# Half of the input loads of a masked Gram kernel are issued from GpSimd's software queue

### Which function is being tuned?

```python
def _L0_rec_ref(x, W):
    F = x.shape[1]
    mask = jnp.triu(jnp.ones((F, F), dtype=x.dtype), k=1)
    gram = jnp.einsum('bfd,bgd->bfg', x, x)
    logit = jnp.einsum('bfg,fg->b', gram, W * mask)
    return logit[:, None]
```

### What was edited?

SyncE loads the even groups alone, as before in two loads of eight triples each. The odd groups are loaded by GpSimd, each in one load of sixteen triples that counts on the first of the slot's two semaphores. GpSimd issues the loads of groups 1, 3 and 5 after it has built the masks, and each later one right after it has halved the group that was in the slot, so that SyncE's wait for VectorE is replaced by the wait that GpSimd's halving has. GpSimd's hardware loop over the groups is written out. TensorE waits once for an odd group, and as before twice for an even one.

```diff
@@ -122,10 +122,10 @@
                       .then_inc(x_loaded[slot][k], 16)
 
 
-            for g in range(GROUPS):
+            for g in range(0, GROUPS, 2):
                 if g >= RING:
                     sp.wait_ge(multiplied, (g - RING + 1) * STEPS)
-                load(g % RING, g // 2, g % 2)
+                load(g % RING, g // 2, 0)
             for i, (a, b) in enumerate(ENDS):
                 b = min(b, END)
                 sp.dma_start(x_end[:, a:b, :], x_triples[:, GROUPS * G + a:GROUPS * G + b, :])\
@@ -145,6 +145,12 @@
 
         @block.gpsimd
         def _(pool):
+            def load(g):
+                first_row = (g // 2 * TURN + 1) * LANES
+                rows = x_rows[first_row:first_row + TURN * LANES, :]
+                pool.dma_start(x_ring[:, g % RING, :, :],
+                               rows.rearrange("(g p) d -> p g d", p=2 * LANES)[0:ALL_LANES, :, :])\
+                    .then_inc(x_loaded[g % RING][0], 16)
 
             pool.memset(mask[:, :], 1.0).then_inc(mask_filled, 1)
             pool.memset(batch_ones[:, :], 1.0).then_inc(ones_filled, 1)
@@ -162,20 +168,19 @@
             pool.wait_ge(ones_filled, 2)
             pool.affine_select(out=batch_ones[:, :], in_=batch_ones[:, :], compare_op=ALU.is_gt, fill=0.0,
                                base=F, pattern=[[F, K]], channel_multiplier=-1).then_inc(ones_ready, 1)
+            for g in range(1, RING, 2):
+                load(g)
 
             def halve(prods):
 
                 return nc.gpsimd.tensor_tensor(prods[:, :, 0:D // 2], prods[:, :, 0:D // 2], prods[:, :, D // 2:D],
                                                ALU.add)
 
-            for g in range(FIRST):
+            for g in range(GROUPS):
                 pool.wait_ge(multiplied, (g + 1) * STEPS)
                 halve(products[:, g % PRODS, ON_ACT:G, :]).then_inc(halved, 1)
-            with pool.Fori(0, ROUNDS) as r:
-                for i in range(RING):
-                    g = FIRST + i
-                    pool.wait_ge(multiplied, (r * RING + g + 1) * STEPS)
-                    halve(products[:, g % PRODS, ON_ACT:G, :]).then_inc(halved, 1)
+                if g % 2 == 1 and g + RING < GROUPS:
+                    load(g + RING)
 
             for i in SHARED[:-1]:
                 a, b = ENDS[i][0] + END_ON_ACT[i], ENDS[i][1]
@@ -191,7 +196,7 @@
             def group(g):
                 for a, b in HEADS:
                     step = g * STEPS + a // STEP
-                    if a % STEP == 0:
+                    if a % STEP == 0 and (a == 0 or g % 2 == 0):
                         pe.wait_ge(x_loaded[g % RING][a // STEP], 16 * (g // RING + 1))
                     if a % STEP == 0 and step >= BUFS:
 
```

### What did one profiled run look like?

How to read it: one execution, slowest core, us unless ns; L and a number is a source line. 1 busy time by engine, 2 the same in 40 slices (tenths; PEclk the granted TensorE clock), 3 DMA queues, 4 the chain that set the end, 5 groups by cost and what they waited for, 6 DMA issues and landing times.

```text
span 167.6 us, 2555 instructions
## 1 busy us (share of the span) xinstructions
PE 157.5 (94%) x376; PEld 62.7 (37%) x376; DVE 127.9 (76%) x136; ACT 118.4 (71%) x767; POOL 50.1 (30%) x55
## 2 busy tenths in 40 slices
PE   7699999999799999999999999999999999999860
PEld 7444444434233343333333334433334333333320
DVE  0068788887678888778888778888878888877792
ACT  3066788867857876677777677788677878668662
POOL 3013223422222343222343222234322234322230
PEclk9999999999999999999999999999999999999997
DMA  4999999999999999999999999999999999999700
GB/s 132 290 290 290 290 291 290 290 290 291 292 272 296 289 292 288 291 288 292 288 290 290 292 286 286 288 291 290 290 290 290 288 290 290 292 291 286 139 0 2
DMA packets 89560, 44.81 MB, mean 267 GB/s; under 512 B 2257, under 2 KB 89553, under 8 KB 89553
## 3 DMA queue, kind: packets, MB, share of 16 engines
q1 hardware_dynamic: 89401, 44.71, 110.8%
q10 hardware_dynamic: 152, 0.02, 0.1%
HBM read 44.71 MB, written 0.01 MB: 267 GB/s over the span
## 4 chain that ended last, share of the span: by engine, by line
issue 59%; POOL 22%; PE 11%; DMA 3%; DVE 2%; POOLq 1%; ACTq 1%; DVEq 0%
POOL products L168 22%; PE y L189 10%; DMA w_lanes<-in_L_rec_W_dram 3%; DVE products L241 1%; POOLq L177 1%; DVE end_products L286 1%; ACTq L317 1%; DVE lane_sums L257 0%; DVE lane_sums L245 0%; POOLq L174 0%; PE end_totals L232 0%; DVE weights L263 0%; DVE end_logits L297 0%; DVE logits L292 0%; DVEq L262 0%
## 5 line engine op out<-in xcount | busy, mean ns | idle before, releaser
L189 PE MATMUL y<-x_ring,weights 120*120 120x512 f32 x336 | 150.6, 607 | 3.5 <-DMA x_ring<-in_r_x_dram 2.1
L304 ACT ACTIVATE products<-products 120x128 f32<-120x128 f32 x378 | 111.2, 295 | 42.4 <-DVE products L241 42.4
L241 DVE TENSOR_TENSOR products<-y,x_ring 120x1024 f32<-120x1024 f32 x84 | 102.9, 1225 | 30.3 <-PE y L189 29.1
L189 PEld LDWEIGHTS y<-x_ring,weights 120*120 120x120 f32 x336 | 55.9, 182 | 93.0 <-issue 46.4
L168 POOL TENSOR_TENSOR products<-products 120x448 f32<-120x448 f32 x42 | 47.7, 1136 | 111.9 <-DVE products L241 111.9
L304 ACT ACTIVATION_READ_ACCUMULATOR products<-products (+1 forms) x378 | 70.6, 187 | 0.0
L245 DVE TENSOR_REDUCE lane_sums<-products 120x448 f32 (+1 forms) x42 | 25.6, 609 | 0.1
L212 PE MATMUL y<-zeros 120*120 120x128 f32 x20 | 4.2, 397 | 1.1 <-DVE zeros L260 1.1
L212 PEld LDWEIGHTS y<-zeros 120*120 120x120 f32 x20 | 4.0, 298 | 1.1 <-DVE zeros L260 1.1
L263 DVE TENSOR_TENSOR weights<-w_lanes,mask 120x120 f32<-120x120 f32 x1 | 0.3, 284 | 5.3 <-DMA w_lanes<-in_L_rec_W_dram 5.3
L206 PEld LDWEIGHTS totals<-batch_ones,lane_sums 120*96 120x96 f32 x12 | 2.0, 163 | 3.1 <-issue 3.1
(11 more groups left out here) (14 smaller groups left out, 2.4 us busy)
## 6 DMA issues: line engine op xcount, KB each, us to landing
x_ring<-in_r_x_dram SPq DMA_DIRECT2D x84, 512.0 KB, 7.3
x_end<-in_r_x_dram SPq DMA_DIRECT2D x2, 240.0 KB, 6.5
x_end<-in_r_x_dram SPq DMA_DIRECT2D x1, 120.0 KB, 4.2
w_lanes<-in_L_rec_W_dram ACTq DMA_DIRECT2D x3, 6.2 KB
x_end<-in_r_x_dram SPq DMA_DIRECT2D x1, 40.0 KB, 4.9
out_dram<-logits SPq DMA_DIRECT2D x1, 6.8 KB
out_dram<-end_logits SPq DMA_DIRECT2D x1, 1.2 KB
out_dram<-end_logits ACTq DMA_DIRECT2D x1, 0.0 KB
```

The source lines that it names most:

```text
L189: return nc.tensor.matmul(into, weights[:, :], moving, start=True, stop=True)
L241: nc.vector.tensor_tensor(products[:, g % PRODS, a:b, :], y[:, (g * STEPS + k) % BUFS, :, :], x_ring[0:LANES, g % RING, a:b, :], ALU.mult) ...
L304: last = nc.scalar.activation(prods[:, j, :], prods[:, j, :], ACT.Copy, accum_out=lane_sums[:, bass.ds(first_sum + j * apart, 1)])
```

### What were the times without the change?

| | |
|---|---|
| median of 3 runs | 169.37 us (169.28 to 169.83) |
| profiled execution, its own time | 169.33 us |
| its span in the profile | 167.6 us |
| TensorE busy | 157.5 us (94%) |
| VectorE busy | 127.9 us (76%) |
| ScalarE busy | 118.4 us (71%) |
| GpSimd busy | 50.1 us (30%) |
| read from HBM | 44.71 MB, 267 GB/s over the span |

### Faster or slower?

The kernel now needs 2.2% more time.

The changed kernel takes 173.07 us (median; 172.76 to 174.22), the kernel before 169.6 us beside it: 1.0215 times as long (95% interval 1.017 to 1.026), 3.5 us slower. The profiled execution of the changed kernel took 174.22 us, the longest of its runs and 1.15 us above their median, with a span of 172.5 us against 167.6.

The account below looks back on a forecast made before the run. The prediction took the transfers, about 290 GB/s, to set the pace. Software loads just fill GpSimd's room, and 0.2 us a pair, 18 times, adds 3.6: 169.4 + 3.6 = 173.0 us, range 162 to 194 us.

Parts of the forecast that it names:

- What bounds the kernel: DMA transfers set the pace at about 290 GB/s, TensorE close behind; SyncE's issue is not the limit.
- The price of a software load: On GpSimd, making a load of 2,048 runs takes 5.3 us, an estimate, just filling its room per pair of groups.
- The 3.6 us that the forecast added: Late first odd groups and halvings that hold VectorE's sums: about 0.2 us a pair, 18 times.
- The other side: DMA engines beat 290 GB/s with two queues or software runs, making under 5.3 us: 163 us; faster by over 0.3%: 0.38.

### Why the prediction had the right time and the wrong reason

The number was right: 173 us forecast, 173.07 measured. Its main term was not.

**What bounds the kernel: held for the rate.** The transfers set the pace before, and the change left their rate alone: 290 GB/s from 22 to 142 us, against 289 before. The Trainium skill, page "DMA: Bandwidth & Descriptors", section "Issuing engines are not separate DMA queues", says that loads from all issuing engines run on the same 16 DMA engines and interleave; this trace agrees, with the same rate from one queue and from two. But in the changed kernel TensorE, behind by then, ran at its own pace from 22 to 108 us and waited for no load.

**The price of a software load: mis-sized by a factor of 4.5.** The forecast put the making of a load of 2,048 runs at 5.3 us, just filling GpSimd's room of 5.3 us per two groups. It took 1.17 us. GpSimd kept 93 us of idle time before its halvings, and no wait of another engine for GpSimd's halving is among the changed kernel's waits. The 3.6 us that the forecast added, 0.2 us a pair of groups, 18 times, for late first odd groups and held-up halvings, came from no measured row and did not arise in that way: nothing waited for a halving, and of the odd groups only group 1 was waited for, once, 1.76 us. That the sum fits is chance.

**The other side, a better rate with two queues: did not happen.** Its condition, a making under 5.3 us, was met, but the rate stayed.

**The cause: the order in which bytes arrive.** The kernel became 3.5 us slower because GpSimd's loads of later groups were moved ahead of SyncE's loads that TensorE needed next, and TensorE stood still for them. The forecast treated the transfers as one stream whose rate alone counts. In truth TensorE needs the groups in order, and two queues deliver them in another. From 12.4 to 17.2 us the engines moved 318 packets from GpSimd's queue and 319 from SyncE's, but the first carry 3.9 KB each and the second 0.5 KB. GpSimd's loads of groups 3 and 5 landed at 16.5 and 20.7 us, ahead of the second half of group 2, which SyncE had issued at 3.2 us and which TensorE needed first. It took 18.71 us to land, until 21.9 us, and by 46 us TensorE was 8.2 us behind the kernel before. Of these, 5.5 us were waits for loads, and some 1.7 us a lower granted clock behind them (52 products in 24.27 us, where at full clock they take 22.6). TensorE then ran without a wait, at 20.79 us for six groups against 21.5 to 22.6 before, and won back 3.9 us by 108 us; near 130 us the next late load of SyncE stopped it again, for 1.86 us. It came to the end 4.46 us behind (163.74 against 159.28 us), although the last of the groups' loads that it waited for landed only 1.0 us later (158.5 against 157.5): 12 products stood behind that load, before only 4. The rest of the 4.9 us between the two profiles lies after VectorE's last copy.

The same page of the Trainium skill, section "Queues, rings and completion order", states that an engine with work from several queues goes round among them and switches at packet boundaries only; the counts of 318 and 319 agree. With group 35 alone in software they were 201 to 149 from 122 to 125 us, so here the turns were not equal everywhere.

**What shows it.** With SyncE loading 41 groups in order and GpSimd group 35 alone, the kernel took 173.43 us (171.7 to 174.33), about as much as with all 21 odd groups in software (173.07): it is no price per load, but one standstill, 3.34 us in the trace, too near the end to be won back. With group 7 alone in software the standstill was 3.06 us, and the lag of 6.3 us that it and a lower clock behind it made was won back by the end: 170.26 us against 169.61. With the first three odd groups put back to SyncE it took 172.51 us, with the last two 173.03, with all five 171.64: neither the start nor the end alone is to blame, as in each of these runs TensorE stood still for other loads too.

**What stays open.** How much of the overtaking is due to the larger packets, and how much to GpSimd issuing a load as soon as its slot is free (group 35 at 117.35 us, where SyncE issues it at 125.5 in the kernel before), was not separated; odd groups from a second hardware queue, with packets of equal size, were not tried. Issuing group 35 at 129.52 us, once the first half of group 34 had landed, made it 178.04 us, since that is 4.0 us after SyncE's issue and a software load took 10.1 us to land, against 7.3; whether a moment without loss lies between was not tried either. Three of the five runs of the kernel with group 35 in software took 173.4 to 174.3 us; the trace, of a run of 171.74, does not explain those. Their granted clock was 0.971 to 0.982, against 0.987 and 0.997 in the two runs of 171.7, so a loss of clock after the standstill would fit, but no trace shows it. A kernel of the changed form with no software load at all was not run; the run with group 7 alone leaves at most 0.65 us for the form itself.

### What carries over to other kernels?

Here the transfers set the pace, and a second queue added no rate; it changed who was served first. Before splitting a stream between queues, ask which load lands when, not only how many bytes fit in a second: a consumer that is only 5% faster than its supply (20.79 us for six groups against 21.9 on average here) needed most of the kernel to win back one standstill of 3 us and the clock lost behind it. A time that comes out as forecast proves no term of the sum; the trace does.

### What did the hardware show that I had not expected?

- GpSimd made a load of 2,048 runs in 1.17 us, 0.57 ns a run, close to SyncE's shortest issue (445 ns for 1,024, 0.43 ns a run).
- The first software packets came late: with the issue at 129.52 us they began near 133.7 us, at the start of the changed kernel near 6.7 us with the issue at 2.2 us. That is over 4 us with the engines busy. The Trainium skill's page "DMA: Bandwidth & Descriptors", section "Latency and other measured facts", gives about 1 us to the first byte on this path; the measurement decides here.
- A standstill can cost clock as well. In the changed kernel, after TensorE had waited 2.71 us, its granted clock was 0.61 of full speed from 21.9 to 26 us. With group 7 alone in software it was 0.50, the level of 1.2 GHz, from 27.5 to 31 us, after a wait of 3.06 us. With group 35 issued at 129.52 us it was 0.57 from 139.7 to 147 us, a mean of the levels 1.2 and 2.4 GHz, after a wait of 6.63 us, and 32 products took 17.08 us instead of some 13.8 (32 x 0.43). But with group 35 alone in software, issued at 117.35 us, it stayed at 1.00 after a wait of 3.34 us.
